# A top-two mixture of experts: choice and products in one block, biases by group, up products three experts ahead

## The edit

Choice and rounds are one block. The biases are made by group: four matmuls into one bank behind the eighth up product of the group, and one addition of 512 columns behind the weighted addition of the fifth expert. The turning of the weights, which only the biases need, comes behind the sixth up product of the first group, and its copy out of PSUM before the third weighted addition. The up product runs three experts ahead of the down product in place of two. GpSimd begins its first low half when the weights are written. The exponential of the choice is now in the same ScalarE program as the Gelus, ahead of the loading of Gelu's table.

```diff
@@ -1130,6 +1130,7 @@
     NG = B // G
     F = 2
     WS = 64.0
+    BIAS_AT = 7
     with ExitStack() as ctx:
         def sb(n, shape, dt=F32):
             return ctx.enter_context(nc.sbuf_tensor(f"m_{n}", shape, dt))
@@ -1157,16 +1158,11 @@
                                                                    sem("w_ready"), sem("wT_done"), sem("wT_ready"))
         b_done, b_added, h_done, h_ready, z_done, z_added = (
             sem("b_done"), sem("b_added"), sem("h_done"), sem("h_ready"), sem("z_done"), sem("z_added"))
-        hhi_ready, hlo_ready = sem("hhi_ready"), sem("hlo_ready")
+        hhi_ready, hlo_ready, ws_ready = sem("hhi_ready"), sem("hlo_ready"), sem("ws_ready")
         ln_ready, pow_ready, stats_ready, ln_steps = sem("ln_ready"), sem("pow_ready"), sem("stats_ready"), sem("ln_steps")
 
 
         with nc.Block() as block:
-
-            @block.scalar
-            def _(act):
-                act.wait_ge(act_ready, 1)
-                act.activation(lg[:], lg[:], ACT.Exp).then_inc(exp_ready, 1)
 
             @block.vector
             def _(dve):
@@ -1196,31 +1192,58 @@
                 c(dve.tensor_scalar(t1[:], t1[:], 0.3, None, ALU.mult))
                 dve.tensor_tensor(wgt[:], wgt[:], t1[:].unsqueeze(2).broadcast_to(wide), ALU.mult).then_inc(w_ready, 1)
                 dve.wait_ge(w_ready, 1)
-                dve.tensor_scalar(wgt_s[:], wgt[:], 1.0 / WS, None, ALU.mult)
-                dve.wait_ge(wT_done, 1)
-                dve.tensor_copy(wT[:], turn_ps[:, 0:2 * P].rearrange("p (h t) -> p h t", h=2)).then_inc(wT_ready, 1)
-
-            @block.tensor
-            def _(pe):
-                pe.wait_ge(w_ready, 1)
-                for half in range(2):
-                    last = pe.transpose(turn_ps[:, half * P:(half + 1) * P],
-                                        wgt[:, 16 * half:16 * half + 16, :].rearrange("p b e -> p (b e)"), m["mat"]["ident"])
-                last.then_inc(wT_done, 1)
-
-        with nc.Block() as block:
+                dve.tensor_scalar(wgt_s[:], wgt[:], 1.0 / WS, None, ALU.mult).then_inc(ws_ready, 1)
+                dve.wait_ge(ws_ready, 1)
+
+                def group(g, u, last=None):
+                    for e in range(E):
+                        n = E * g + e
+                        if n == 2:
+                            dve.wait_ge(wT_done, 1)
+                            dve.tensor_copy(wT[:], turn_ps[:, 0:2 * P].rearrange("p (h t) -> p h t", h=2)).then_inc(wT_ready, 1)
+                        dve.wait_ge(z_done, n + 1)
+                        wait(dve, z_added, n)
+                        if e == BIAS_AT - 2:
+                            dve.wait_ge(b_added, g + 1)
+                        for i in range(G):
+                            x = m["x"][:, G * g + i, :]
+                            w = wgt_s[:, G * g + i, e:e + 1]
+                            last_op = dve.scalar_tensor_tensor(x, z_ps[:, e % 2, i, :], w, x, ALU.mult, ALU.add)
+                        last_op.then_inc(z_added, 1)
+                        if e == BIAS_AT - 3:
+                            dve.wait_ge(b_done, g + 1)
+                            dve.wait_ge(z_added, n + 1)
+                            x = m["x"][:, G * g:G * g + G, :].rearrange("p i d -> p (i d)")
+                            dve.tensor_tensor(x, x, b_ps[:, u, :], ALU.add).then_inc(b_added, 1)
+                    dve.wait_ge(z_added, E * (g + 1))
+                    for i in range(G):
+                        last_op = dve.bn_stats(m["stats"][:, G * g + i, :], m["x"][:, G * g + i, :])
+                    last_op.then_inc(stats_ready, 1)
+                    if isinstance(g, int) and g == NG - 2:
+                        dve.wait_ge(stats_ready, NG - 1)
+                        moments(dve, m, Chain(dve, ln_steps), slice(0, 28))
+                        dve.sem_inc(ln_ready, 1)
+
+                over_batches(dve, group, NG)
 
             @block.tensor
             def _(pe):
                 pe.wait_ge(m["m_in"], 48)
 
-                for half in range(2):
-                    def bias(b, u, last=None):
-                        wait(pe, b_added, b + 16 * half - 1)
-                        pe.matmul(b_ps[:, u, 0:D], wT[:, half, :], m["m_b2"][:, b, :], start=True, stop=True)\
-                            .then_inc(b_done, 1)
-
-                    over_batches(pe, bias, 16)
+                def turn_weights():
+                    pe.wait_ge(w_ready, 1)
+                    for half in range(2):
+                        last = pe.transpose(turn_ps[:, half * P:(half + 1) * P],
+                                            wgt[:, 16 * half:16 * half + 16, :].rearrange("p b e -> p (b e)"), m["mat"]["ident"])
+                    last.then_inc(wT_done, 1)
+
+                def bias(g, u):
+                    wait(pe, wT_ready, 1)
+                    wait(pe, b_added, g - 1)
+                    for i in range(G):
+                        b = G * g + i
+                        last = pe.matmul(b_ps[:, u, i * D:i * D + D], wT[:, b // 16, :], m["m_b2"][:, b % 16, :], start=True, stop=True)
+                    last.then_inc(b_done, 1)
 
                 def up(g, e):
                     n = E * g + e
@@ -1250,17 +1273,23 @@
                     for e in range(E):
 
                         up(g, e)
-                        if e >= 2:
-                            down(g, e - 2)
-                        elif not (isinstance(g, int) and g == 0):
-                            down(g - 1, E - 2 + e)
+                        if g == 0 and e == 5:
+                            turn_weights()
+                        if e == BIAS_AT:
+                            bias(g, u)
+                        if e >= 3:
+                            down(g, e - 3)
+                        elif g > 0:
+                            down(g - 1, E - 3 + e)
 
                 over_batches(pe, group, NG)
-                down(NG - 1, E - 2)
-                down(NG - 1, E - 1)
+                for e in range(E - 3, E):
+                    down(NG - 1, e)
 
             @block.scalar
             def _(act):
+                act.wait_ge(act_ready, 1)
+                act.activation(lg[:], lg[:], ACT.Exp).then_inc(exp_ready, 1)
                 act.preload_act_table(ACT.Gelu)
 
                 def group(g, u, last=None):
@@ -1280,6 +1309,8 @@
 
             @block.gpsimd
             def _(pool):
+                pool.wait_ge(w_ready, 1)
+
                 def group(g, u, last=None):
                     for e in range(E):
                         n = E * g + e
@@ -1291,38 +1322,6 @@
 
                 over_batches(pool, group, NG)
                 inverse_roots(nc, pool, m, ln_ready, 1, pow_ready, 0, slice(0, 28))
-
-            @block.vector
-            def _(dve):
-                for half in range(2):
-                    def bias(b, u, last=None):
-                        dve.wait_ge(b_done, b + 16 * half + 1)
-                        x = m["x"][:, b + 16 * half, :]
-                        dve.tensor_tensor(x, x, b_ps[:, u, 0:D], ALU.add).then_inc(b_added, 1)
-
-                    over_batches(dve, bias, 16)
-                dve.wait_ge(b_added, B)
-
-                def group(g, u, last=None):
-                    for e in range(E):
-                        n = E * g + e
-                        dve.wait_ge(z_done, n + 1)
-                        wait(dve, z_added, n)
-                        for i in range(G):
-                            x = m["x"][:, G * g + i, :]
-                            w = wgt_s[:, G * g + i, e:e + 1]
-                            last_op = dve.scalar_tensor_tensor(x, z_ps[:, e % 2, i, :], w, x, ALU.mult, ALU.add)
-                        last_op.then_inc(z_added, 1)
-                    dve.wait_ge(z_added, E * (g + 1))
-                    for i in range(G):
-                        last_op = dve.bn_stats(m["stats"][:, G * g + i, :], m["x"][:, G * g + i, :])
-                    last_op.then_inc(stats_ready, 1)
-                    if isinstance(g, int) and g == NG - 2:
-                        dve.wait_ge(stats_ready, NG - 1)
-                        moments(dve, m, Chain(dve, ln_steps), slice(0, 28))
-                        dve.sem_inc(ln_ready, 1)
-
-                over_batches(dve, group, NG)
 
         sem.clear()
 
```

## The program it belongs to

```python
probs = jax.nn.softmax(mla_out @ router_w + router_b, axis=-1)
topw, topi = jax.lax.top_k(probs, TOPK)            # TOPK = 2, E = 8
topw = topw / (topw.sum(-1, keepdims=True) + 1e-08)
combine = jnp.sum(jax.nn.one_hot(topi, E, dtype=probs.dtype) * topw[..., None], axis=-2)
h1 = jnp.einsum('bsd,edf->ebsf', mla_out, w1) + b1[:, None, None, :]      # D=128, hidden 256
h1 = jax.nn.gelu(h1, approximate=False)
h2 = jnp.einsum('ebsf,efd->ebsd', h1, w2) + b2[:, None, None, :]
moe_out = jnp.einsum('bse,ebsd->bsd', combine, h2)
return hs + 0.3 * moe_out
```

## The kernel as it stood

| | us |
|---|---|
| three runs, median | 1949.17 |
| three runs, lowest and highest | 1946.4 and 1954.39 |
| the profiled execution, its own time | 1946.05 |
| its span in the profile | 1944.3 |
| busy over the span: PE, PE weight loads, DVE, ACT, POOL | 1659.3, 1287.3, 1264.4, 1257.9, 508.0 |

### One profiled run, no edit

The page is one execution under the profiler, slowest core; times in us unless marked ns, Lnnn a source line. Parts: engine busy times, 40 slices in busy tenths (PEclk is TensorE's granted clock), DMA queues, the critical chain, the costliest instruction groups (busy, mean ns, idle before and its releaser), DMA issues. The chain is left out here.

```text
span 1944.3 us, 67796 instructions
## 1 busy us (share of the span) xinstructions
PE 1659.3 (85%) x27632; PEld 1287.3 (66%) x27632; DVE 1264.4 (65%) x3300; ACT 1257.9 (65%) x2320; POOL 508.0 (26%) x734
## 2 busy tenths in 40 slices
PE   2999758875676999969996999988879999996998
PEld 2888647762333788847774667654458888875887
DVE  3788547757224576644455787767658888885565
ACT  2899427752223788829894666655458888872888
POOL 1122216664003122228884111122120000003000
PEclk9999859987897899979998999998889999996999
DMA  7000000000000000000000000000020000000000
GB/s 287 32 3 3 2 1 2 2 2 0 3 3 35 34 3 3 3 1 2 2 2 1 3 3 3 2 2 1 2 88 3 3 3 3 3 3 1 14 18 18
DMA packets 10003, 29.11 MB, mean 15 GB/s; under 512 B 2122, under 2 KB 6619, under 8 KB 8548
## 3 DMA queue, kind: packets, MB, share of 16 engines
q1 hardware_dynamic: 9268, 21.95, 3.0%
q10 hardware_dynamic: 432, 2.83, 0.4%
HBM read 22.68 MB, written 2.10 MB: 13 GB/s over the span
## 5 line engine op out<-in xcount | busy, mean ns | idle before, releaser
L354 DVE TENSOR_REDUCE a_mx<-a_s 128x8 f16<-128x1024 f32 x320 | 390.7, 1221 | 144.3 <-PE a_s L676 143.6
L516 ACT ACTIVATE big<-a_s 128x1024 f32<-128x1024 f32 x256 | 262.6, 1026 | 69.6 <-PE a_s L690 68.8
L236 POOL COPY a_vx<-a_v 128x128 f32<-128x128 f32 (+1 forms) x128 | 35.6, 278 | 633.4 <-issue 596.4
L690 PE MATMUL a_s<-negident,a_mx 128*128 128x128 f16 x2560 | 198.9, 221 | 0.0
L690 PEld LDWEIGHTS a_s<-negident,a_mx 128*128 128x128 f16 x2560 | 159.9, 100 | 22.5 <-issue 0.4
L1289 POOL TENSOR_TENSOR m_h_lo<-m_h,m_h_hi 128x512 f16<-128x512 f32 x128 | 145.7, 1160 | 54.3 <-ACT m_h_hi L1277 32.7
L676 PE MATMUL a_s<-a_kst,a_qst 32*128 32x128 f16 x2560 | 128.1, 218 | 18.8 <-ACT big L516 14.2
L704 PE MATMUL a_o<-big,a_vx 128*32 128x128 f32 x4096 | 138.4, 276 | 0.0
L1314 DVE SCALAR_TENSOR_TENSOR x_all<-m_z_ps,m_wgt_s,x_all 128x128 f32<-128x128 f32 x256 | 72.1, 344 | 90.8 <-PE m_z_ps L1245 90.5
L676 PEld LDWEIGHTS a_s<-a_kst,a_qst 32*128 32x128 f16 x2560 | 74.0, 93 | 85.8 <-issue 62.8
L684 PE MATMUL a_s<-a_qst,a_kst 32*128 32x128 f16 x2560 | 127.7, 218 | 0.7 <-DVE a_mx L354 0.6
(11 more groups left out here) (353 smaller groups left out, 5332.6 us busy)
## 6 DMA issues: line engine op xcount, KB each, us to landing
pool<-in_e_w SPq DMA_DIRECT2D x2, 2048.0 KB, 10.2
ctxT<-in_ctxT ACTq DMA_DIRECT2D x1, 2048.0 KB, 9.4
x_all<-in_x SPq DMA_DIRECT2D x4, 512.0 KB, 12.6
pool<-in_m_w SPq DMA_DIRECT2D x2, 1024.0 KB, 5.9
pool<-in_z_wa SPq DMA_DIRECT2D x1, 2048.0 KB, 8.0
pool<-in_z_wb SPq DMA_DIRECT2D x1, 2048.0 KB, 12.5
out<-z_o SPq DMA_DIRECT2D x32, 64.0 KB, 1.5
mats<-in_mats SPq DMA_DIRECT2D x1, 1472.0 KB
```

Source lines behind the costliest of these rows:

```text
L354: dve.tensor_reduce(mx[:, p % 2, :], s_ps[:, pair(p)].rearrange("p i j t -> p (i j) t"), AX.X, ALU.max).then_inc(mx_ready, 1)
L516: act.activation(pr[:, u if NH == 1 else p // 2, pair(p)], s_ps[:, pair(p)], ACT.Exp, scale=scale).then_inc(p_ready, 1)
L690: last = pe.matmul(s_ps[:, i, j, :], mx[:, p % 2, 4 * n + j:4 * n + j + 1].broadcast_to([P, P]), m["negident"][:], start=False, stop=True, ...
```

## On the chip

New time over old: 0.9911, so faster.

| | before | after |
|---|---|---|
| median of the comparison, us | 1951.7 (1946.4 to 1954.39, 4 runs) | 1934.03 (1932.32 to 1934.64, 4 runs) |
| span of the profiled execution, us | 1944.3 | 1930.5 |
| the mixture, from the first operation of the choice to the first normalisation of the next attention, us | 1040.33 - 835.87 = 204.46 | 1028.85 - 836.97 = 191.88 |

The ratio is 0.9911, with a 95% interval of 0.9886 to 0.9937: 12 to 22 us faster. In the two traces the span is 13.8 us shorter, and the mixture is 12.6 us shorter. The median before is 1951.7 and not 1949.17 as ahead of the prediction, because the comparison has a fourth execution, of 1954.22 us.

What follows compares the result with a forecast made beforehand. TensorE was taken to bound the kernel once products run, with choice and biases in series ahead; 15.8 + 3.9 + 3.3 - 7.5 - 0.4 - 4.6 = 10.5 us off 1949.17 gave 1938.5 us, range 1933 to 1943.5.

Steps and rivals of the forecast that it cites:

- The rounds start 15.8 us earlier: Head of the rounds: with the serial bias stretch removed, products needing low halves start about 848.4, 15.8 us earlier.
- Three up products are done during the choice, 3.9 us: During the choice: three up products, half of 2.63 us each, are done before the rounds, saving 3.9 us.
- The biases cost 7.5 us in the rounds: Rounds, on TensorE: 32 bias products, two matmul instructions each, 0.12 us apart, add 7.5 us for 64.
- The turning: Transposes of the weights, needed for the biases: they add 0.4 us.
- The clock costs 4.6 us: Start of the products: nine us at granted clock 0.50 after TensorE resumes now fall on products and lose 4.6 us.
- An extra expert in flight closes 3.3 us of waits: Loop's head and end: 3.3 us of waits beyond 64 x 2.63 us, closed by an extra expert in flight.
- The strongest way to slower: Products after the choice: granted clock stays at half for 30 us more, costing 15 us, giving 1953 us; no own chance.
- The milder one: Bias products in the rounds: at the old pace of half a microsecond each, leaving 1947 us; no own chance given.

## Afterwards

### Why the prediction was right in direction and range, and where its terms were off

The main cause is the end of the serial bias stretch. Before, 32 matmuls and 32 additions took turns for 16.3 us between the choice and the rounds; now they are 0.88 us in each of eight groups, 7.1 us on TensorE. With the biases by group alone, on the kernel before, the mixture was 8.7 us shorter (204.5 to 195.8), of 12.6 us for the whole change; the rest of the change alone, with the biases put back, gave 5.9 (198.5).

The forecast was 1938.5 us with a range of 1933 to 1943.5; measured were 1934.0, inside it. The forecast took 10.5 us off; the mixture became 12.6 us shorter, the traces' spans 13.8, and the medians 17.7. The kernels differ only in the mixture, so 12.6 is what the terms are held against. That the medians differ by 5 us more is not shown to come from the change: four executions of the kernel before had a median of 1951.7 us, and 20 others of it 1948.5. Taken from that, 12.6 us leave 1935.9, inside the range as well.

- **The rounds start 15.8 us earlier: right.** The first up product that had to wait for a low half starts 849.75 - 836.97 = 12.8 us into the mixture; before, the first product of the rounds started at 864.16 - 835.87 = 28.3. That is 15.5 us.
- **Three up products are done during the choice, 3.9 us: right.** They run from 836.98 to 845.4, and their price in the rounds, half of 2.63 us each, is gone.
- **The biases cost 7.5 us in the rounds: right in size.** They cost 0.88 us a group, 7.1 us. Taking the price of one float32 matmul instruction from another stage of the same shape (0.12 us from start to start) held within half a microsecond. The turning cost 0.2 us, and 0.4 were forecast.
- **The clock costs 4.6 us: mis-sized; it was 2.6 on TensorE and 2.15 in the mixture.** The prediction carried over the nine us at half clock from the bias stretch before, whose matmuls waited for an addition each. With up and down products the clock was granted at 1.00 about three us after they began when only the biases were moved, and about five us after in the changed kernel. There two rounds took 7.89 us in place of 5.27, so the half clock cost TensorE 2.6 us. With TensorE kept at work through the 4.36 us gap the clock stayed at 1.00 and the mixture took 189.73 us against 191.88: 2.15 us less. The Trainium skill says in "TensorE: Matmul & The Clock Gate", section "What's actually happening", that the default state is throttled and activity releases it. The trace agrees: 0.50 through the choice before, and 1.00 in the filled gap.
- **An extra expert in flight closes 3.3 us of waits: mis-sized, and for the wrong reason.** TensorE's waits in the rounds went from 3.0 to 1.4 us, so 1.6 were closed. Of these, 1.2 are the waits between the first three up products, which are now made during the choice, and 0.4 stood at the tail. The depth closed none of them: with all else changed and up products two experts ahead, TensorE's last product started no later (188.6 against 188.9 us into the mixture). The mixture took 193.1 us then, 1.2 more, all of it at the end of the block.
- **Left out: the end of the block.** GpSimd computes the next normalisation's power, 4.8 us, behind its last low half, and before the change this ended the block: VectorE idled 2.18 us until the next attention. After, it idles 0.74 us. That is 1.4 us that no term of the forecast held, and 1.2 of them are what the third expert ahead gives. GpSimd's last low half, and so the power, comes earlier: GpSimd ends 0.4 us ahead of VectorE, and with two ahead it ended 1.1 us behind it. The depth alone does not do it, since with three ahead and the biases put back the end was only 0.2 us shorter than before; why it takes both was not tried. The prediction followed TensorE and VectorE to the end and did not look at what GpSimd still had in its queue.

The measured terms make the sum: 15.5 + 3.9 + 1.6 - 7.1 - 0.2 - 2.6 + 1.4 = 12.5 us, against 12.6 measured. The forecast's 10.5 us came as near as it did partly by luck: the clock was priced 2.0 us too high and the closed waits 1.7 us too high, and the two errors nearly cancel. What is left of the miss is the 1.4 us at the end of the block and some tenths.

The strongest way to slower, a clock starved at half for 30 us more of products, did not come: some five us of the rounds lay at half clock. The milder one, bias products at their old pace of half a microsecond each, did not come either: they took 0.22 us each.

### What to carry to other kernels

Small matmuls and small additions that take turns ahead of a loop cost their waits for each other in full. Moved into a loop that TensorE bounds, they cost only TensorE's own time, here 7.1 us for 16.3, and that price could be read from another stage with the same shape. Filling a serial chain with early products was worth those products (3.9 us) and the waits between them (1.2 us), and a gap behind them can cost the clock again. Gains read from two halves of a change need not add up: here both shortened the same wait at the tail. Before pricing a stage's end, look at the last operation of every engine in its block, here GpSimd's power.

### What the runs showed of the hardware that was not expected

- **The clock falls back in a gap of 4.4 us.** In the changed kernel it had risen to 1.00 at about 845, during the third up product. It stayed there for some three us without a matmul, fell to 0.50 at about 848.3, and was back at 1.00 only at about 855, after five us of further matmuls. Eighteen matmuls whose results nothing uses, put into the gap, made the whole mixture 2.15 us shorter.
- **The rest of the program has more than one length.** The hashed mixture, two stages later and the same code in all kernels, took 109 to 111 us in four traces (the kernels before and after, the changed one with the biases put back, and the changed one with up products two ahead) and 116 in the other three. The windows over it, of the kernel after and of the one with the filled gap, give stretch, length, busy time of PE, PE weight loads, DVE, ACT and POOL (with their instructions), granted clock, DMA share and GB/s. The granted clock is lower in the long one:

```profile
1298.80:1408.80 110.00, 86.94 (x1025) 47.14 (x1025) 77.93 (x190) 53.46 (x84) 28.86 (x22) 0.89 0.01 1
```

```profile
1299.50:1415.40 115.90, 94.60 (x1024) 51.98 (x1024) 77.20 (x188) 52.79 (x84) 28.31 (x21) 0.83 0.01 1
```

  Span less mixture was 1738.6 to 1746.1 us over the seven kernels, so a whole-kernel difference of some us between two profiled executions says little about a change in one stage; the stage's own length does. What sets the clock in that mixture was not tried.
- **GpSimd subtractions that run beside it triple a VectorE operation with two inputs** (0.42 to 1.26 us) and leave reductions alone (0.42). With GpSimd not held back, the choice took 18.8 us in place of 10.6.
